# Gate and up adapters as stacked fp32r rows through DRAM scratch, with tanh for the sigmoid, an earlier split of down's first columns and an output stored by batches

## The diff under test

B of gate and up is gathered, three copies of each adapter, into a DRAM scratch in which 96 rows hold a pair of batches: (copy, batch of the pair, rank). A matmul over these 96 rows then has B high, B high and B low against t high, t low and t high. A is laid out in three copies too, so that the products with A give t in three copies. B is loaded from the scratch for each tile of F and split by ScalarE and VectorE; t is split once. Each fp32 product of 512 columns becomes two fp32r products of 256. The sigmoid is 0.5 * (1 + tanh(x / 2)). GpSimd's slice copies go. Down's adapter columns are split in two pieces, the first ahead of the last tile of gate/up, and the first batch of down uses PSUM banks 5 and 7. The second part of down's weights is loaded in one transfer. The output is stored by batches.

```diff
+PAIRS, COPIES = NB // 2, 3
+STACK = COPIES * 2 * R
...
# SyncE: gather into scratch, load by tiles
+            for b in range(NB):
+                row = sp.value_load(ids[0:1, b:b + 1], min_val=0, max_val=15)
+                for c in range(COPIES):
+                    at_row = (2 * c + b % 2) * R
+                    sp.dma_start(b_dram[:, at_row:at_row + R, b // 2], a["b_gu"][ds(row, 1)].rearrange("o f r g n -> (o f) r g n")
+                                 ).then_inc(b_stacked, 16)
...
+            def load_b(f, par):
+                wait(sp, up_done, 2 * f - 2)
+                sp.dma_start(b_raw[par][:], b_dram[ds(f, 1)].rearrange("o s q g n -> (o s) q g n")).then_inc(b_loaded[par], 16)
...
+            sp.wait_ge(b_stacked, 16 * COPIES * NB)
+            load_b(0, 0)
+            load_b(1, 1)
...
-            sp.wait_ge(out_added, GROUPS)
-            sp.dma_start(out, acc[:]).then_inc(stored, 16)
-            sp.wait_ge(stored, 16)
+            for b in range(NB):
+                sp.wait_ge(out_added, HB * (STEPS - NB + b + 1))
+                sp.dma_start(out[:, b:b + 1], acc[:, b:b + 1]).then_inc(stored, 16)
+            sp.wait_ge(stored, 16 * NB)
...
# GpSimd
-            over_hidden(pool, b_slices)
+            for name, dst in a_pair.items():
+                for c in range(COPIES):
+                    for half in range(2):
+                        pool.tensor_scalar(dst[:, :, :, c, half * R:(half + 1) * R],
+                                           a_raw[name][:].rearrange("p (q o) k r -> p o k q r", o=2)[:, half],
+                                           1.0, 1.0, ALU.mult, ALU.mult).then_inc(rows_laid, 1)
...
# TensorE
-            for w, bank in ((a_gate, 4), (a_up, 6)):
-                for hf in range(2):
+            for n, (name, bank) in enumerate((("a_gate", 4), ("a_up", 6))):
+                pe.wait_ge(rows_laid, 2 * COPIES * (n + 1))
+                for q in range(PAIRS):
                     for k in range(KD):
-                        mm = pe.matmul(ps[:, bank + hf], w[:, k], xb[:, k, hf * HALF:(hf + 1) * HALF],
+                        mm = pe.matmul(ps[0:STACK, bank + q // 2, pair_cols(q % 2)],
+                                       a_pair[name][:, k, q].rearrange("p c r -> p (c r)"), xb[:, k, pair_cols(q)],
                                        start=k == 0, stop=k == KD - 1)
...
-                        pe.matmul(ps[:, 2 * g + hf], b_now[par][:, g], t[:, hf * HALF:(hf + 1) * HALF],
-                                  start=False, stop=True).then_inc(done, 1)
+                        if hf == 0 and g == 0:
+                            pe.wait_ge(b_low, f + 1)
+                        if isinstance(f, int) and f == 0:
+                            pe.wait_ge(t_ready, 2 * g + hf + 1)
+                        for q in (2 * hf, 2 * hf + 1):
+                            mm = pe.matmul(ps[:, 2 * g + hf, pair_cols(q % 2)], b_pair[par][:, q, g], t[:, pair_cols(q)],
+                                           start=False, stop=q % 2 == 1)
+                        mm.then_inc(done, 1)
...
# down
-                        pe.wait_ge(cols_low, b + 1)
+                        pe.wait_ge(cols_low, 2 * b + 1 if b == 0 else 2 * b + 2)
...
+                        if f == SPLIT_F:
+                            pe.wait_ge(cols_low, 2)
...
-                        for cols, bank, at_col in HALVES[par]:
+                        for cols, bank, at_col in down_halves(b):
...
# ScalarE
+            def split_b(f, par):
+                act_e.wait_ge(b_loaded[par], 16 * (f // 2 + 1))
+                act_e.copy(b_pair[par][:], b_raw[par][:]).then_inc(b_high, 1)
...
-                    act_e.activation(sil[hf][:], ps[:, hf], ACT.Exp, scale=-1.0).then_inc(exp_g, 1)
+                    act_e.activation(sil[hf][:], ps[:, hf], ACT.Tanh, scale=0.5).then_inc(tanh_g, 1)
...
             for f in range(SPLIT_F):
                 high_down(f)
+            high_cols(0, 0)
...
             for f in range(SPLIT_F, FT):
                 high_down(f)
-            high_cols(0)
...
# VectorE
+                rows = slice(2 * 2 * R, STACK)
+                dve.tensor_tensor(b_pair[par][rows], b_raw[par][rows], b_pair[par][rows].bitcast(F32), ALU.subtract
+                                  ).then_inc(b_low, 1)
...
-                dve.tensor_scalar(sil[hf][:], sil[hf][:], 1.0, None, ALU.add).then_inc(silu_step, 1)
-                dve.reciprocal(sil[hf][:], sil[hf][:]).then_inc(silu_step, 1)
-                dve.tensor_tensor(sil[hf][:], ps[:, hf], sil[hf][:], ALU.mult).then_inc(silu_step, 1)
+                dve.scalar_tensor_tensor(out=sil[hf][:], in0=sil[hf][:], scalar=1.0, in1=ps[:, hf],
+                                         op0=ALU.add, op1=ALU.mult).then_inc(silu_step, 1)
```

More of the change, by code:

```diff
@@ L43, with build @@
 NEG = -1e30
-def build(nc, a, out, x3_dram, turn_dram):
+def build(nc, a, out, x3_dram, turn_dram, b_dram):
     ds = bass.ds
@@ L105, in build @@
     own = small.take("own", [P, NB])
+    own_pair = small.take("own_pair", [P, 2])
     neghalf = small.take("neghalf", [P, REP])
@@ L177, in build @@
     sil = [y.take(f"sil{i}", [P, HALF]) for i in range(2)]
-    b_now = [y.take(f"b_now{i}", [P, 2, P]) for i in range(2)]
-    y = Region(r_arena + 16 * KB, 22 * KB + 512)
+    b_raw = [y.take("b_raw0", [STACK, PAIRS, 2, P])]
     a_down = y.take("a_down", [P, NB, FT, R])
     r_wd = y.at
[L182 to L187, removed]
+    a_pair = {n: y.take(n, [P, KD, PAIRS, COPIES, 2 * R]) for n in ("a_gate", "a_up")}
+    b_raw.append(y.take("b_raw1", [STACK, PAIRS, 2, P]))
+    act_first = Region(r_arena + 33 * KB, 5 * KB + 512).take("act_first", [P, FT, T], F32R)
+    y = Region(r_kv, 16 * KB)
+    t_pair = [y.take(n, [STACK, NT], F32R) for n in ("t_gate", "t_up")]
+    y = Region(r_kv + 8 * KB, 8 * KB)
+    b_pair = [y.take(f"b_pair{i}", [STACK, PAIRS, 2, P], F32R) for i in (1, 0)][::-1]
+    y = Region(r_kv + 8 * KB, 4 * KB)
     a_raw = {n: y.take(f"{n}_raw", [P, NB, KD, R]) for n in ("a_gate", "a_up")}
@@ L211, in build, with down_halves, down_out, down_rank @@
     W_COLS, A_COLS = slice(R, R + D), (slice(R + D, DW), slice(0, R))
-    HALVES = (((slice(R, R + 256), 0, 0), (slice(R + 256, DW), 1, 0)),
-              ((slice(0, R + 256), 2, 0), (slice(R + 256, R + D), 3, R)))
-    W_OUT, T_OUT = ((slice(0, 2), slice(0, 256)), (slice(2, 4), slice(R, R + 256))), ((1, slice(256, 256 + R)), (2, slice(0, R)))
+    FIRST, EVEN, ODD = (5, 7), (0, 1), (2, 3)
+    def down_halves(b):
+        if b % 2:
+            return (slice(0, R + 256), ODD[0], 0), (slice(R + 256, R + D), ODD[1], R)
+        lo, hi = FIRST if b == 0 else EVEN
+        return (slice(R, R + 256), lo, 0), (slice(R + 256, DW), hi, 0)
+    def down_out(b):
+        if b % 2:
+            return slice(ODD[0], ODD[1] + 1), slice(R, R + 256)
+        lo, hi = FIRST if b == 0 else EVEN
+        return slice(lo, hi + 1, hi - lo), slice(0, 256)
+    def down_rank(b):
+        return (ODD[0], slice(0, R)) if b % 2 else ((FIRST if b == 0 else EVEN)[1], slice(256, 256 + R))
     def high_of(b):
@@ L236, in build @@
         l0_small_loaded, l0_loaded, ids_loaded, rows_loaded = sem("l0_small_loaded"), sem("l0_loaded"), sem("ids_loaded"), sem("rows_loaded")
-        lora_loaded = sem("lora_loaded")
+        lora_loaded, b_stacked = sem("lora_loaded"), sem("b_stacked")
+        b_loaded = [sem(f"b_loaded{i}") for i in range(2)]
+        b_high, b_low, own_ready, t_step = sem("b_high"), sem("b_low"), sem("own_ready"), sem("t_step")
         gu_loaded = [sem(f"gu_loaded{i}") for i in range(2)]
-        wd_loaded = [sem(f"wd_loaded{i}") for i in range(3)]
+        wd_loaded = [sem(f"wd_loaded{i}") for i in range(2)]
         w2_loaded = [sem(f"w2_loaded{i}") for i in range(2)]
@@ L264, in build @@
         x1_high, x1_low, gu_high, gu_low = sem("x1_high"), sem("x1_low"), sem("gu_high"), sem("gu_low")
-        slice_ready, gate_done, up_done, exp_g, silu_step, act_ready = (
-            sem("slice_ready"), sem("gate_done"), sem("up_done"), sem("exp_g"), sem("silu_step"), sem("act_ready"))
+        gate_done, up_done, tanh_g, silu_step, act_ready = (
+            sem("gate_done"), sem("up_done"), sem("tanh_g"), sem("silu_step"), sem("act_ready"))
         l2_out, x3_summed, x3_turned = sem("l2_out"), sem("x3_summed"), sem("x3_turned")
@@ L355, in splits, with pair_cols @@
             return SPLITS.get((phase, s), ((), (), (), ()))
+        def pair_cols(q):
+            return slice(q * 2 * T, (q + 1) * 2 * T)
         def key_tile(t):
@@ L379, in _ @@
                     sp.dma_start(dst[:, b], a[name][ds(row, 1)].rearrange("o p k r -> (o p) k r")).then_inc(lora_loaded, 16)
-                for dst, name in ((b_gate, "b_gate"), (b_up, "b_up"), (b_down, "b_down")):
-                    sp.dma_start(dst[b * R:(b + 1) * R, :],
-                                 a[name][ds(row, 1)].rearrange("o r f -> (o r) f")).then_inc(lora_loaded, 16)
```

(140 more changed lines are left out.)

## The program it belongs to

```
x = x + L0(x)      # base + routed adapters
x = x + L1(x)      # gated MLP with one adapter for each batch, rank 16, H 512, F 1376
x = x + L2(x)      # one 512x512 weight for each batch
x = x + L3(x)      # attention over a paged cache, 8 batches, 128 tokens

# L1:
def lora_add(base, inp, A, B):
    t = einsum('bri,bni->bnr', A[idx], inp)
    return base + einsum('bor,bnr->bno', B[idx], t) * 0.5
gate = lora_add(einsum('bnh,fh->bnf', x, W_gate), x, A_gate, B_gate)
up   = lora_add(einsum('bnh,fh->bnf', x, W_up), x, A_up, B_up)
act  = silu(gate) * up
down = lora_add(einsum('bnf,hf->bnh', act, W_down), act, A_down, B_down)
```

## The kernel as it stood

| what | value |
|---|---|
| time, median of 3 runs | 1497.29 us |
| profiled execution, time | 1494.56 us |
| its span | 1492.9 us |
| mean granted clock of TensorE | 0.986 |
| busy TensorE / VectorE / ScalarE / GpSimd | 96% / 69% / 56% / 42% |
| DMA traffic of the whole run | 112.43 MB, mean 75 GB/s |
| DMA traffic in the first fortieth of the span (37 us) | 228 GB/s |

### Profiler output for the unedited kernel

The page is one execution under the profiler, slowest core; times in us unless marked ns, Lnnn a source line. Parts: engine busy times, 40 slices in busy tenths (PEclk is TensorE's granted clock), DMA queues, the critical chain, the costliest instruction groups (busy, mean ns, idle before and its releaser), DMA issues. The chain is left out here.

```text
span 1492.9 us, 31588 instructions
## 1 busy us (share of the span) xinstructions
PE 1432.6 (96%) x7328; PEld 1162.8 (78%) x7328; DVE 1030.6 (69%) x2072; ACT 838.7 (56%) x2167; POOL 620.4 (42%) x794
## 2 busy tenths in 40 slices
PE   7999998997699999999999999999999999999996
PEld 4467776996478888887888888888888887888885
DVE  5357877564476766787677778777766877667763
ACT  1112112443466666777666667676666777666662
POOL 1000000000355555655555556555555655555551
PEclk9999998999899999999999999999999999999998
DMA  9111012344122222332122233422221432222201
GB/s 228 54 64 43 28 56 70 129 156 168 38 52 54 55 54 66 111 109 82 52 58 53 53 102 91 124 53 54 54 60 52 136 98 65 54 67 55 53 7 57
DMA packets 128339, 112.43 MB, mean 75 GB/s; under 512 B 86946, under 2 KB 108451, under 8 KB 125523
## 3 DMA queue, kind: packets, MB, share of 16 engines
q1 hardware_dynamic: 115490, 73.03, 18.1%
q0 software_dynamic: 7408, 31.63, 6.7%
q10 hardware_dynamic: 5312, 6.29, 1.2%
HBM read 102.49 MB, written 8.39 MB: 74 GB/s over the span
## 5 line engine op out<-in xcount | busy, mean ns | idle before, releaser
L550 POOL TENSOR_SCALAR prob<-prob,rden 128x640 f32<-128x640 f32 x256 | 212.3, 835 | 243.6 <-DVE rden L1679 243.4
L1242 ACT CAST pt_h<-ps 128x512 fp32r<-128x512 f32 x320 | 184.5, 588 | 221.9 <-PE ps L910 221.0
L1685 DVE TENSOR_TENSOR pt_l<-ps,pt_h 128x512 fp32r<-128x512 f32 x320 | 217.0, 688 | 128.8 <-ACT pt_h L1242 128.3
L1674 DVE CUSTOM_DVE_ANT_0 ps<-ps,mask,rs_q 128x640 f32<-128x640 f32 x256 | 226.6, 886 | 20.4 <-PE ps L896 17.8
L1236 ACT ACTIVATE prob<-ps,negmax 128x640 f32<-128x640 f32 x256 | 206.0, 806 | 58.5 <-DVE negmax L1674 56.6
L910 PE MATMUL ps<-ident,prob 128*128 128x128 f32 x1280 | 182.0, 272 | 0.0
L557 POOL TENSOR_TENSOR k_l<-kc,k_h 128x512 fp32r<-128x512 f32 x64 | 83.3, 1302 | 219.7 <-ACT k_h L1248 219.7
L910 PEld LDWEIGHTS ps<-ident,prob 128*128 128x128 f32 x1280 | 153.7, 140 | 25.5 <-POOL prob L550 0.6
L708 PE MATMUL ps<-w_h,x_hl 128*128 128x512 f32 x384 | 160.6, 418 | 6.3 <-DVE w_l L1573 3.5
L710 PE MATMUL ps<-w_h,x_hl 128*128 128x512 f32 x384 | 152.5, 397 | 0.0
L709 PE MATMUL ps<-w_l,x_hl 128*128 128x512 f32 x384 | 151.9, 396 | 0.0
(11 more groups left out here) (223 smaller groups left out, 3300.8 us busy)
## 6 DMA issues: line engine op xcount, KB each, us to landing
kc<-in_k_cache SPq DMA_DIRECT2D x512, 32.0 KB, 1.8
vc<-in_v_cache SPq DMA_DIRECT2D x512, 32.0 KB, 1.8
x_hl<-x_scratch POOLq DMA_DIRECT2D x30, 512.0 KB, 3.9
w_raw<-in_w SPq DMA_DIRECT2D x8, 1024.0 KB, 5.0
turn<-turn_scratch SPq DMA_DIRECT2D x32, 256.0 KB, 2.6
w_raw<-in_wq POOLq DMA_DIRECT2D x6, 1024.0 KB, 5.9
w_raw<-in_wo POOLq DMA_DIRECT2D x6, 1024.0 KB, 5.5
w_gu<-in_w_gu SPq DMA_DIRECT2D x11, 512.0 KB, 3.3
```

Of the source, the lines that this page charges most:

```text
L550: pool.tensor_scalar(prob[s][:, h], prob[s][:, h], rden[:, s, h:h + 1], 1.0, ALU.mult, ALU.mult).then_inc(prob_ready, 1)
L1242: act_e.copy(pt_h[(s + t) % 2][:], ps[:, PT[t % 2]]).then_inc(pt_high, 1)
L1674: dve.tensor_tensor_reduce(x, x, mask[par][:], rs_q[:, s, h:h + 1], 3.4e38, ALU.add, ALU.min, negmax[:, s, h:h + 1]).then_inc(masked, 1)
L1685: dve.tensor_tensor(pt_l[x][:], ps[:, PT[t % 2]], pt_h[x][:].bitcast(F32), ALU.subtract).then_inc(pt_low, 1)
```

## On the chip

Change in run time: -2.9%.

The changed kernel takes 1453.38 us (median of 4 runs, 1450.57 to 1455.03) against 1497.11 us (median of 4, 1494.56 to 1498.95): the ratio is 0.9707, 95% interval 0.9685 to 0.9730, some 44 us or 2.9% faster. The profiled execution's span fell from 1492.9 to 1448.8 us, by 44.1 us.

What follows compares the result with a forecast made beforehand. The prediction took TensorE to bound the kernel where the change acts. Its terms, 26 (adapter products) + 8.5 (boundary to down) + 5 (last store) - 1.5 (costs), gave 38 us off: 1459 us, range 1446 to 1471.

Steps and rivals of the forecast that it cites:

- main step: Gate/up: TensorE bounds it; two fp32r products replacing each fp32 adapter product save about 0.60 us x 44 = 26 us.
- the costs set against them: Before and in gate/up: more A products, perhaps 1 us, and a possible scratch stall; 1.5 us taken off the gain.
- VectorE's savings lie off the path: Gate/up: VectorE's and GpSimd's savings are off TensorE's path, so no gain was counted for them.
- The boundary to down: Before down's first batch: earlier first columns and free banks gain 8 to 9 us of 9.5 us idle and slow clock.
- The end: Output store at the end: 256 KB left, about 2 us, instead of 2 MB in 7.1 us, gives 5 us.
- The rival: Scratch copy ahead of gate/up: 1 KB rows at quarter rate take 150 us, giving about 1554 us; chance of slower 0.03.

## Review

### Why the prediction was right, and where a step of it was not

The prediction gave 1459 us (1446 to 1471), 38 us off; measured were 1453.4 us, 44 us off. Its main step was right and carried the result. One step was wrong, two terms were sized too low, and the costs set against them did not come.

- **The main cause.** Most of the 44 us come from the number format of the adapter product in gate/up. The step was that TensorE bounds this stage, and that an fp32 product of 0.87 us in each of 44 units (a unit is gate or up for one half of the tokens and one tile of F) would become two fp32r products of 0.25 to 0.30 us, 26 us in all. This is what happened: a unit went from 3.62 to 2.99 us, gate/up from 163.15 to 135.15 us, 28.0 of the 44.1 us. It is shown, not only argued: with the same stacked products read as fp32, and all else kept, the kernel took 26.6 us more, a unit 3.60 us and gate/up 162.5 us again. The term was 2 us low because the price of the pair was taken from down's products of 256 and 272 columns, 0.12 us each at best plus a margin; here the next product starts 0.24 us behind the start of the pair.
- **The step that failed: VectorE's savings lie off the path.** This is true of the kernel before, where the tanh sigmoid alone leaves gate/up at 163.1 us; it is not true of the kernel after. VectorE had 127 us of work against TensorE's 163. The change takes TensorE to 135 us and adds the split of B to VectorE. With the old sigmoid put back into the changed kernel, VectorE works 13.07 us on each tile of F without a pause, TensorE needs 11.95 us for it, and TensorE waits: the kernel took 16 us more, and in the profiled execution gate/up was 7.2 us longer (142.3 us) and down's first batch 7.7 us. So tanh is what lets the fp32r products give their whole gain. Of the 13.07 us two reciprocals of 3.35 us are half; the split of B is 1.22 us of them, and without it VectorE would stay just under TensorE's 11.95 us (an estimate from these rows). The Trainium skill says in "VectorE: DVE Perf Modes", section "First, the fixed hardware budget", that a reciprocal runs as an iterative divide with a repeat count of 8. It gives no time for it; the trace has 3.35 us against 0.43 us for the addition over the same 512 elements and 0.69 us for a product that reads PSUM, so the reciprocal is the dear one, but no run here shows that the repeat count sets its time.
- **The boundary to down.** The step was that the first adapter columns, split earlier and into free banks, give back 8 to 9 us of 7.4 us of idle TensorE and 2.1 us of half clock. The change gave back 10.1 us here: 7.5 us of idle and 2.6 us in down's first batch. But the prediction laid it to the columns alone, and that is wrong, so that this term came out near is in part luck. With only the columns put late again, 3.7 us of idle and 2.7 us of slow clock returned, not 7.5 and 2.6. The other half of the idle was the reciprocal of the last half of gate/up and the product behind it: with tanh alone in the kernel before, the gap shrank from 7.5 to 3.7 us, and the kernel became 3.0 us faster (1.2 to 4.9). Neither part is enough: with early columns and the old sigmoid, TensorE stops for 6.2 us after seven tiles of down.
- **The end.** The step was 5 us from a last store of 256 KB in place of 2 MB. From the start of the last addition to the end it was 8.2 us and is 3.5 us, a gain of 4.7 us; the store lands in 2.0 instead of 7.1 us. The Trainium skill, in "DMA: Bandwidth & Descriptors", section "Anatomy of one DMA — SWDGE (gpsimd) path", gives 2.0 us plus the bytes at 436 GB/s for transfers issued by GpSimd, an estimate of 2.6 us for 256 KB. The one here, issued by SyncE, was shorter at 2.0 us, and the measurement decides.
- **The costs set against it.** The prediction took off 1.5 us for more A products and a possible stall on the scratch; neither came, and the profiled execution gained 1.4 us ahead of gate/up. Of these, 0.8 us are a wait for t that TensorE no longer has before the first product; the rest is within what this point moved from run to run (80.75 to 84.63 us with the same code). The A products of 96 rows took 13.7 us, against 14.0 us for those of 128 before. The copy did not stall TensorE: the first split of B was done at 76.4 us, and the first product that reads it began at 84.16 us. ScalarE waited 1.5 us for the DMA, unseen by TensorE, as the timeline of ScalarE and VectorE after shows:

```profile
73.59 1.05 ACT L1105 CAST b_pair<-b_raw 96x1024 fp32r<-96x1024 f32 x1 [1.46 <-DMA b_raw<-stack_scratch]
73.93 1.22 DVE L1512 TENSOR_TENSOR gu_l<-w_gu,gu_h 128x1024 fp32r<-128x1024 f32 x1
75.18 1.22 DVE L1518 TENSOR_TENSOR b_pair<-b_raw,b_pair 32x1024 fp32r<-32x1024 f32 x1
```

- **The rival.** The way to a slower kernel, a scratch copy at a quarter of the early DMA rate (150 us), did not occur: the 24 copies were issued from 30.9 us on, and the first load of B, which waits for all of them, was issued at 66.4 us, some 35 us later, near the 38 us that the prediction's sum had for them.

So the difference of 6 us to the prediction is 2 us in gate/up, 1.5 us at the boundary and 3 us at the start (1.5 us of costs that did not come and 1.4 us gained, not all by the change), less 0.3 us at the end. Undone one at a time, the number format (26.6 us), tanh (16 us) and the early columns (6.4 us) already make 49 us, more than the whole. They are not to be added: how much tanh is worth depends on the others, 16 us in the changed kernel and 3.0 us in the kernel before.

### What to carry to other kernels

When a change speeds up the engine that bounds a stage, hold the busy time of the second engine, with the work that the change adds to it, against the new length of the stage and not against the old one: 127 us on VectorE were harmless beside TensorE's 163 us; with the split of B on top, 13.07 us for each tile, they were too much beside 11.95 us. Idle time at a boundary between stages is a chain of queued work; read the chain from the idle engine's releaser back, and count every operation in it, before crediting all of it to one reordered item. A small full-precision product amid split ones can be dear: here it was a quarter of a unit (0.87 of 3.62 us) although it is one product of thirteen.

### What the runs showed of the hardware

- The fp32 product of 128 rows and 512 columns held TensorE for 0.87 us, where an fp32r product of the same columns holds it for 0.23 us; two fp32r products of 96 rows and 256 columns together took 0.24 us. In fp32, two products of 96 rows and 256 columns were no cheaper than one of 128 rows and 512: the unit was 3.60 against 3.62 us.
- An idle gap of 3.7 us ahead of down was followed by a first batch of 10.7 us at a mean clock of 0.72 in one kernel, and by one of 8.1 us at 1.00 in another. So in these runs a gap of 3.7 us was followed by either clock; with 7.5 us of idle, the stretch behind it began at 0.50, that is 1.2 GHz.
- Tanh took ScalarE 0.60 us for 512 columns, the same as the exponential (both 599 ns). On VectorE, the reciprocal of 512 columns took 3.35 us, a product that reads PSUM 0.69 us.
